# Pairwise bilinear products of 32 fields: jobs of eight fields by 16 inner values, two summed as one, with a new schedule of sums and adds

## What was changed

The 24 fields 0 to 23 stay in quads; the eight fields 24 to 31 become "oct" jobs: two fields against eight fields with 16 inner values in each of the two steps, so that two oct jobs (s = 0 and 1) together cover the 64 values. GpSimd issues a DMA that adds the first of the two to the second after both own adds (24 such merges), and only the merged tile is summed, against `ones_oct` with four columns. The program then has 70 jobs for 68. The number of chunks is 496 before and after; the sums fall from 136 to 116.

The sums are placed after single chunks, evenly over the list of chunks and about 30 chunks late, where before they came after whole halves. The table PLAN has one letter for each half: g and G add on GpSimd, d and D add by DMA, and G, D and : give the first chunk's multiply to GpSimd. Adds on GpSimd go from 76 to 80, adds by DMA from 36 to 28 (and 24 merges come on top), multiplies on GpSimd from 31 to 37, chunks on VectorE from 465 to 459. `prod0` has 8 buffers for 9, the multipliers 4 for 3, and all but the first two loads of weights are issued by ScalarE's queue.

```diff
-P0BUF = 9
+P0BUF = 8
 P1BUF = 5
 WBUF = 8
-MBUF = 3
+MBUF = 4
 PLACES = 16
-SKIPPED = 8
-SUM_LAG = 6
+SUM_LAG = 30
...
+OCT = FIELDS - 8
+OCTS = range(OCT // 2 - 1, -1, -1)
+GROUPS = range(OCT // 4 - 1, 0, -1)
 DIAG = [(12, 13, 14, 15), (8, 9, 10, 11), (4, 5, 6, 7), (0, 1, 2, 3)]
-PLAIN = [("pair", 7), ("diag", 0), ("pair", 6), ("diag", 1), ("pair", 5), ("pair", 4), ("diag", 2), ("pair", 3),
-         ("pair", 2), ("diag", 3), ("pair", 1), ("pair", 0)]
+PLAIN = [("pair", 15, 14), ("pair", 14, 12), ("pair", 14, 13), ("diag", 0, 0), ("pair", 15, 12), ("pair", 15, 13),
+         ("pair", 13, 12), ("pair", 11, 10), ("diag", 1, 0), ("pair", 9, 8), ("pair", 7, 6), ("diag", 2, 0),
+         ("pair", 5, 4), ("diag", 3, 0), ("pair", 3, 2), ("pair", 1, 0)]
 def jobs_in_order(b):
...
-    quads = [("quad", g, k) for g in range(FIELDS // 4 - 1, 0, -1)
-             for k in (range(2 * g) if b == 0 else range(2 * g - 1, -1, -1))]
-    spread = len(PLAIN) if b == 0 else len(PLAIN) - 1
+    quads = [("quad", g, k) for g in GROUPS for k in (range(2 * g) if b == 0 else range(2 * g - 1, -1, -1))]
+
+    edge = 3
+    at = [edge + i * (len(quads) - 2 * edge) // (len(OCTS) - 1) for i in range(len(OCTS))]
+    items = []
+    for n, quad in enumerate(quads, 1):
+        items.append([quad])
+        items += [[("oct", s, OCTS[i]) for s in range(2)] for i in range(len(OCTS)) if at[i] == n]
+    spread = len(PLAIN) - b
     out = []
-    for n, job in enumerate(quads, 1):
-        out.append(job)
-        out += [PLAIN[i] for i in range(len(PLAIN)) if min((i + 1) * len(quads) // spread, len(quads)) == n]
+    for n, item in enumerate(items, 1):
+        out += item
+        out += [PLAIN[i] for i in range(len(PLAIN)) if min((i + 1) * len(items) // spread, len(items)) == n]
     return out
...
+def split(m):
+
+    return HALVES[m][0][0] in ("quad", "oct")
+
+
+def merged_into_next(m):
+    return HALVES[m][0][:2] == ("oct", 0)
+
+
+def takes_a_merge(m):
+    return HALVES[m][0][:2] == ("oct", 1)
+
+
+
+SUMMED = [m for m in range(NH) if not merged_into_next(m)]
+PLACE_OF = {}
+group, place = 0, 0
+for m in SUMMED:
+    width = 2 if takes_a_merge(m) else 1
+    if place + width > PLACES:
+        group, place = group + 1, 0
+    PLACE_OF[m] = (group, place)
+    place += width
+GROUPS_OF_SUMS = group + 1
...
+PLAN = ("gG.DggG.dgG.gdgg.GdGg.GD.gGgd.gGgd.DgG.Dggg.dG.ggDg.Ggdg.Ggg:dggg:ggD."
+        "gD.gGgg.dGgd.Gggg.Dggg:dGg.gdGg.Gdd.GgGd.Gggd.Ggd:gggG.dGgg:ddgg.ggg..")
+DMA_ADDS = {m for m in range(NH) if PLAN[m] in "dD"}
+GPSIMD_MULTIPLIES = {m for m in range(NH) if PLAN[m] in "GD:"}
...
-def lag_of(m):
-
-    return min(SUM_LAG, m + 2, max(1, (NH - 1 - m) // 2 + 1))
+def sums_in_order():
+
+
+
+    after = [[] for _ in CHUNKS]
+    for n, m in enumerate(SUMMED):
+        latest = chunks_before(min(m + P0BUF - takes_a_merge(m), NH)) - 1
+        after[min(max(n * len(CHUNKS) // len(SUMMED) + SUM_LAG, chunks_before(m + 1) + 13), latest)].append(m)
+    return after
+
+
+SUMS_AFTER = sums_in_order()
...
+            act.wait_ge(first_x_loaded[1], 16)
+            for m in range(2, WBUF):
+                load_weights(act, m)
+
+            act.wait_ge(ones_ready, 5)
+            for f in range(8):
+                rows = slice(16 * f, 16 * f + 16)
+                act.dma_start(ones_oct[rows, 28 + f % 4:29 + f % 4], ones_pair[rows, 30:31]).then_inc(ones_oct_ready, 16)
+
             stored = 0
-            for m in range(NH):
-                for i, (h, c) in enumerate(chunks_of(m), chunks_before(m)):
-                    if by_gpsimd(m, h, c):
-
-                        act.wait_ge(t_ready, i + 1)
-                        nc.scalar.activation(prod0[:, m % P0BUF, c], tps[:, i % TBUF], ACT.Copy).then_inc(taken, 1)
-                last = summed_through(stored) - 1
-                if last < NH - 1 and last + lag_of(last) <= m:
+            for i, (m, h, c) in enumerate(CHUNKS):
+                if (h, c) == (0, 0) and WBUF <= m + WBUF - 1 < NH:
+                    load_weights(act, m + WBUF - 1)
+                if by_gpsimd(m, h, c):
+
+                    act.wait_ge(t_ready, i + 1)
+                    nc.scalar.activation(prod0[:, m % P0BUF, c], tps[:, i % TBUF], ACT.Copy).then_inc(taken, 1)
+                if i and stored < GROUPS_OF_SUMS - 1 and SUMMED[summed_through(stored) - 1] in SUMS_AFTER[i - 1]:
                     store(stored)
                     stored += 1
...
-                if job[0] == "quad":
+                if split(m):
                     end = chunks_before(m + 1)
                     pool.wait_ge(prod_ready, dve_before(end))
                     if gpsimd_before(end) > gpsimd_before(end - 4):
                         pool.wait_ge(multiplied, gpsimd_before(end))
-                    buf = quads_before(m) % P1BUF
+                    buf = split_before(m) % P1BUF
                     total = into.rearrange("p c a n -> p (c a n)")
                     other = prod1[:, buf].rearrange("p c a n -> p (c a n)")
                     if m in DMA_ADDS:
                         pool.dma_start(total, other, accum_op=ALU.add).then_inc(dma_added[buf], 16)
                     else:
                         nc.gpsimd.tensor_tensor(total, total, other, ALU.add).then_inc(added, 1)
+                if takes_a_merge(m):
+
+                    pool.wait_ge(added, gpsimd_adds_before(m + 1))
+                    first = prod0[:, (m - 1) % P0BUF].rearrange("p c a n -> p (c a n)")
+                    pool.dma_start(total, first, accum_op=ALU.add).then_inc(merged[MERGES.index(m) % 2], 16)
...
-                    if (h, c) == (1, 0) and quads_before(m) >= P1BUF:
-
-                        wait_for_add(QUADS[quads_before(m) - P1BUF])
+                    if (h, c) == (1, 0) and split_before(m) >= P1BUF:
+
+                        wait_for_add(SPLIT[split_before(m) - P1BUF])
                     if job[0] == "diag":
                         last = diag_chunk(slot, job[1], c, i % TBUF)
                     else:
                         last = full_chunk(slot, movers[0], h, c, i % TBUF)
                     last.then_inc(t_ready, 1)
+                    for done in SUMS_AFTER[i]:
+                        sum_half(done)
             def sum_half(m):
                 job, _ = HALVES[m]
-                group, place = place_of(m)
-                first = m == 0 or place == 0
-                if first and group:
+                group, place = PLACE_OF[m]
+                if place == 0 and group:
                     for row in range(2):
                         pe.wait_ge(sums_copied[row], group)
                 if job[0] == "quad":
                     wait_for_add(m)
-                    ones = ones_quad
+                    ones = ones_quad[:, 30 - 2 * place:62 - 2 * place]
+                elif job[0] == "oct":
+                    if m == MERGES[0]:
+                        pe.wait_ge(ones_oct_ready, 16 * 8)
+
+                    pe.wait_ge(merged[MERGES.index(m) % 2], 16 * (MERGES.index(m) // 2 + 1))
+                    ones = ones_oct[:, 28 - 2 * place:60 - 2 * place]
                 else:
                     end = chunks_before(m + 1)
                     pe.wait_ge(prod_ready, dve_before(end))
                     if gpsimd_before(end) > gpsimd_before(end - 2):
                         pe.wait_ge(multiplied, gpsimd_before(end))
-                    ones = ones_pair
-                end = place == PLACES - 1 or m == NH - 1
+                    ones = ones_pair[:, 30 - 2 * place:62 - 2 * place]
+                end = m == SUMMED[summed_through(group) - 1]
                 for row in range(2):
                     for q in range(4):
                         last = nc.tensor.matmul(rps[32 * q:32 * q + 32, row, :],
-                                                ones[E * row:E * row + E, 30 - 2 * place:62 - 2 * place],
+                                                ones[E * row:E * row + E, :],
                                                 prod0[E * row:E * row + E, m % P0BUF, q // 2, q % 2, :],
-                                                start=first, stop=end)
+                                                start=place == 0, stop=end)
                 last.then_inc(half_summed, 1)
...
-            summed = 0
             for m in range(NH):
                 half(m)
-                while summed < m and summed + lag_of(summed) <= m:
-                    sum_half(summed)
-                    summed += 1
-            while summed < NH:
-                sum_half(summed)
-                summed += 1
...
+            elif job[0] == "oct":
+                for f in range(8):
+                    pair = pair_number(2 * job[2] + row, OCT + f)
+                    order[n, row, f] = pair
+                    for h in range(2):
+                        at, inner = 128 * h + 16 * f, 16 * (2 * job[1] + h)
+                        w[n, row, :, at:at + 16] = by_in[pair][:, inner:inner + 16]
...
```

More of the change, by code:

```diff
@@ L14 @@
 TBUF = 3
-P0BUF = 9
+P0BUF = 8
```

(136 more changed lines are left out.)

## What the kernel has to compute

```python
# x: (2048, 32, 64) float32, kernel: (64, 496, 64) float32
row, col = np.triu_indices(32, k=1)          # the 496 pairs of fields
p = x[:, row]
q = x[:, col]
out = jnp.einsum('bni,oni,bno->bn', p, kernel, q)
```

## Where the time went without the edit

| What | Value |
|---|---|
| time, median of 3 runs | 570.51 us (570.36 to 571.81) |
| profiled execution, its own time | 571.38 us |
| its span in the trace | 569.6 us |
| TensorE matmul (PE) busy | 560.3 us, 98% |
| VectorE (DVE) busy | 533.2 us, 94% |
| GpSimd (POOL) busy | 453.2 us, 80% |
| ScalarE (ACT) busy | 43.2 us, 8% |
| chain that ended last | PE 90%, DVE 4%, DMA 3%, POOL 1%, rest 2% |
| DMA queues, share of 16 engines' span | accumulating DMAs of GpSimd 33.6%, loads of SyncE 29.7%, stores 2.1% |
| granted TensorE clock | 1.0 in all 40 slices |

### One profiled run, no edit

The page is one execution under the profiler, slowest core; times in us unless marked ns, Lnnn a source line. Parts: engine busy times, 40 slices in busy tenths (PEclk is TensorE's granted clock), DMA queues, the critical chain, the costliest instruction groups (busy, mean ns, idle before and its releaser), DMA issues.

```text
span 569.6 us, 21569 instructions
## 1 busy us (share of the span) xinstructions
PE 560.3 (98%) x10144; PEld 197.4 (35%) x10144; DVE 533.2 (94%) x467; ACT 43.2 (8%) x49; POOL 453.2 (80%) x154
## 2 busy tenths in 40 slices
PE   7999999999999999999999999999999999999996
PEld 1323433433343333333333333333333343333331
DVE  3998899999999999999999999999999999999995
ACT  1101100000000000001000100000000000001000
POOL 1999999859777888788887779597777977779594
PEclk9999999999999999999999999999999999999999
DMA  8977485745853755749999656576585575675621
GB/s 271 405 238 193 113 212 106 197 108 167 204 121 87 192 155 110 185 107 295 339 339 294 187 131 167 120 164 154 104 241 118 118 185 129 168 182 121 181 61 53
DMA packets 38489, 99.97 MB, mean 176 GB/s; under 512 B 3968, under 2 KB 21376, under 8 KB 33792
## 3 DMA queue, kind: packets, MB, share of 16 engines
q0 software_dynamic: 5184, 37.75, 33.6%
q1 hardware_dynamic: 30768, 56.37, 29.7%
q10 hardware_dynamic: 2448, 4.46, 2.1%
HBM read 56.10 MB, written 4.72 MB: 107 GB/s over the span
## 4 chain that ended last, share of the span: by engine, by line
PE 90%; DVE 4%; DMA 3%; POOL 1%; issue 1%; SPq 1%; ACT 0%; ACTq 0%; POOLq 0%; DVEq 0%
PE tps L376 69%; PE rps L444 19%; DVE prod L487 3%; PE tps L384 2%; DMA prod<-prod 2%; DMA xs<-x_t 1%; POOL prod L363 1%; POOL prod L349 0%; SPq L283 0%; ACT sums L307 0%; ACT prod L317 0%; SPq L282 0%; SPq L260 0%; ACTq L309 0%; DVE sums L492 0%
## 5 line engine op out<-in xcount | busy, mean ns | idle before, releaser
L487 DVE TENSOR_TENSOR prod<-tps,mult 128x1024 f32<-128x1024 f32 x433 | 495.6, 1218 | 27.9 <-PE tps L376 26.8
L376 PE MATMUL tps<-xs,weights 64*32 64x512 f32 x7680 | 455.1, 591 | 3.2 <-DMA xs<-x_t 2.2
L363 POOL TENSOR_TENSOR prod<-prod 128x2048 f32<-128x2048 f32 x76 | 348.6, 4601 | 86.9 <-DVE prod L487 84.7
L376 PEld LDWEIGHTS tps<-xs,weights 64*32 64x32 f32 x7680 | 147.2, 106 | 282.9 <-DVE prod L487 137.2
L444 PE MATMUL rps<-prod,ones_quad 64*32 64x512 f32 x1792 | 123.1, 589 | 0.8 <-DMA prod<-prod 0.8
L349 POOL TENSOR_TENSOR prod<-prod,mult 128x1024 f32<-128x1024 f32 x31 | 76.3, 2463 | 5.3 <-ACT prod L317 5.3
L317 ACT ACTIVATE prod<-tps 128x1024 f32<-128x1024 f32 x31 | 31.8, 1025 | 434.9 <-PE tps L376 434.9
L444 PEld LDWEIGHTS rps<-prod,ones_quad 64*32 64x32 f32 x1792 | 37.9, 107 | 59.4 <-issue 54.7
L361 POOL DMA_DIRECT2D prod<-prod x36 | 31.5, 875 | 15.7 <-DVE prod L487 11.8
L487 DVE TENSOR_TENSOR prod<-tps,xs 128x1024 f32<-128x1024 f32 x32 | 37.6, 1219 | 3.2 <-PE tps L376 3.0
L444 PE MATMUL rps<-prod,ones_pair 64*32 64x512 f32 x384 | 27.2, 590 | 0.0
(11 more groups left out here) (6 smaller groups left out, 0.7 us busy)
## 6 DMA issues: line engine op xcount, KB each, us to landing
prod<-prod POOLq DMA_DIRECT2D x36, 1024.0 KB, 9.1
mult<-x_multipliers SPq DMA_DIRECT2D x21, 1024.0 KB, 6.9
xs<-x_t SPq DMA_DIRECT2D x31, 512.0 KB, 13.0
weights<-w_t SPq DMA_DIRECT2D x112, 128.0 KB, 5.6
sums_t<-sums ACTq DMA_DIRECT2D x17, 256.0 KB, 3.3
weights<-w_t SPq DMA_DIRECT2D x24, 64.0 KB, 5.3
mult<-x_multipliers SPq DMA_DIRECT2D x4, 256.0 KB, 5.9
xs<-x_t SPq DMA_DIRECT2D x2, 256.0 KB, 4.7
```

What stands on the lines that cost most here:

```text
L363: nc.gpsimd.tensor_tensor(total, total, other, ALU.add).then_inc(added, 1)
L376: last = nc.tensor.matmul(tps[32 * q:32 * q + 32, buf, row, :], weights[E * row:E * row + E, slot, at:at + 32], x_part(row, k, c), start=T ...
L487: nc.vector.tensor_tensor(into, tps[:, i % TBUF], multiplier(m, h, c), ALU.mult).then_inc(prod_ready, 1)
```

## Forecast, written ahead of the run

The prediction took TensorE to bound the kernel: 570.5 us, less 17.4 us for 20 sums fewer, plus 3 us of losses, gave 556 us, range 549 to 566 us.

## Timing with the edit

The kernel now needs 0.57% more time.

The changed kernel takes 573.3 us (median; 569.67 to 574.63) against 569.33 us for the kernel before, timed beside it: ratio 1.0057, 95% interval 1.0035 to 1.0078. It is slower by 0.6%: some 3 us by the ratio, 4 by the medians. Forecast was 556 us and faster.

A forecast was written before the change was run, and what follows sets the result against it.

The forecast's parts named there:

- 3 us lost elsewhere: Losses added to the forecast time: 2 us for chunks passing at the start without a sum, 1 us for late merges.
- the sum's price: On TensorE, on the path that sets the end: twenty sums fewer at 0.87 us each save 17.4 us.
- VectorE's pace: VectorE beside TensorE: 1.14 us per chunk at the steady rate, nearer 1.02 us back to back, so it can follow.
- The start: First part of the run: about 30 chunks pass without a sum, where VectorE is the slower engine; 2 us lost.
- 505 forecast: GpSimd's adds, multiplies and DMA issues: 505 us against 456 before, 91% of the new span, mostly fitting into waits.
- late ones: Merges landing late before their sums: now and then TensorE waits for one; 1 us lost.
- GpSimd as the bound: Whole run: GpSimd's 505 us in strict order plus some 70 us of waits stall TensorE before sums; 575 us; slower 0.12.

## Review

### Why the prediction was wrong

The forecast was 556 us, from 17.4 us saved by 20 sums fewer on TensorE and 3 us lost elsewhere. The kernel took 573.3 us, 0.6% more than before.

**The main cause.** Two causes together. Taking sums (16 matmul instructions each) from TensorE saves little, since VectorE, at 1.131 us per multiply from start to start and with three PSUM buffers between the two, needs almost as long for its multiplies (526 us) as TensorE for its chunks and sums (542 us): with 20 sums left out of the kernel before, and nothing else changed, the time fell by 3.6 us, not by 17. And eight tiny DMAs that build `ones_oct`, 5.05 us of issue time on ScalarE ahead of its first copy out of PSUM, hold TensorE up at the start: with these eight issued later, and nothing else changed, the changed kernel took 566.67 us, 0.9% under the kernel before (571.81 us beside it) instead of 0.6% over it. The small gain was there, and the start took more than it gave.

**The step that failed: the sum's price.** The rate of 54.5 ns per matmul instruction, 0.87 us per sum, is about right; what failed is that a sum lies on the path that sets the end, so that 20 of them are worth 17.4 us. TensorE showed busy without a gap from 70 to 280 us, but the modelled ends of its matmuls cover short waits: by start times, chunks and sums of the kernel before were 9.8 us late in all between 40 and 540 us, against 0.7 us in which it showed idle. The Trainium skill (Perfetto Trace Analysis, "Identifying the Most-Contended Engine") says that busy time of matmuls is no good measure of how close a kernel is to its limit, and the traces agree: busy 210.00 of 210 us stood for 3856 instructions in the kernel before and for 3924 with VectorE's multiplies halved. With VectorE's multiplies halved, the kernel before took 561.97 us, and 545.42 us when the 20 sums were left out as well: 16.6 us (17.3 by the ratios), their full price. So the price is right for TensorE's own work, but with whole multiplies four fifths of it turned into waits for the PSUM buffers that VectorE frees.

**The step that hid it: VectorE's pace.** The prediction held that VectorE could follow, at 1.02 us a chunk (one multiply of 128 x 1024 products) back to back, from 13 instructions and 13.20 us of busy time in a stretch cut at 10 and 25 us. That count takes an instruction that sticks out of the stretch for a whole one: the first of the 13 had begun at 9.08 us, the last ended at 25.96. A run of eleven in the same trace gives 1.136 us from start to start, and the long stretch that the prediction took for a slower pace, 203.66 us for 179, gives 1.138. The right number was at hand: 465 chunks at 1.131 us (the median of the trace) are 526 us of work beside TensorE's 632 x 0.858 = 542 us for its chunks and sums. After 20 sums fewer TensorE has 525 us and VectorE 519 us, and neither has much room to catch up. That a sum or a copied chunk at a wrong moment then makes one of them wait is argued from these totals; measured is that TensorE's lateness between 40 and 540 us doubled, from 9.8 to 20.6 us.

**The start: seen, but a quarter of its size, and for another reason.** The prediction put 2 us on chunks that pass at the start without sums. The traces show TensorE 7.2 us later in the first 40 us. The changed kernel gained 1.5% with the eight `ones_oct` DMAs alone issued later, and 1.3% with six loads of weights put back on SyncE as well (by the ratios to the kernel before, 7 to 9 us). Chunks that pass without sums cost little of it: waits for VectorE's buffers in these 40 us were 2.1 us before and 2.6 us after. What did it is ScalarE's queue, which the prediction passed over: 15 DMA issues and the table load, in program order, ahead of the first copy, at 17.87 us instead of 13.17. TensorE then idled for 4.65 us up to 18.94, and its granted clock was 0.51 from 17 to 24 us, the 1.2 GHz level for the first three chunks behind the gap, which took 2.5 us longer.

**Right: GpSimd.** Its work came out at 501 us busy against 505 forecast, its idle time for VectorE fell from 85 to 38 us, and TensorE waited 0.5 us in all for adds on GpSimd and for no merge (the prediction had 1 us for late ones). The way to a slower time that the prediction named, GpSimd as the bound, did not happen; the time ended on that side by another road.

**The sum.** By ratios, an estimate since the runs lie on different chips: 20 sums fewer, -3.6 us; the start, +7 to +9 us; all else (jobs of another shape, spread sums, the table, 24 merges), about nil. That leaves 3 to 5 us more, and some 3 us were measured. Open is what the spread sums and the table are worth each, and what six chunks fewer on VectorE gain; they weren't tried alone, so that a gain and a loss may hide in that nil, nor was the number of `tps` buffers varied. The changed kernel with the weights and the eight DMAs put back (ratio 0.9929) is no faster, within its interval, than the kernel before with 20 sums left out (0.9937).

### What to carry to other kernels

Before you price work taken from a busy engine, get the true pace of its neighbour from start to start in a long unbroken run: where both are within a few per cent, with few buffers between, most of what you take can turn into waiting, as four fifths did here. Cut the neighbour's work in half in a test, and the price of the first engine's work shows. When DMA issues move to an engine that also computes, count what stands ahead of its first computation in program order: a DMA of a few bytes still takes its time to issue (0.63 us here), and a late first copy holds up the engine that waits for its buffer.

### What the runs showed of the hardware that was not expected

- A DMA of 16 partitions by 4 bytes took ScalarE's queue no less time to issue than one of 64 or 128 KB: eight took 5.05 us to issue (0.63 us each), the six loads of weights just ahead of them 3.50 us (0.58 us each). Over the whole run of the changed kernel a load of weights took 0.33 us to issue (median of 138; 0.33 to 1.38), about half of a tiny one (0.61); why is open.
- VectorE's multiply of 1024 values out of PSUM lasts 1.217 us, but back to back the next starts after 1.131 us, so each overlaps its neighbour by 0.09 us. The mean duration is too high a pace, and busy time in a short stretch divided by the count too low.
